# Two kinds of -max delivery, paired exponentials and a new order in an attention and expert layer

### What is the reference?

```python
def attention(x):                     # x: 512 x 128, 16 heads of 8
    q, k, v = x @ Wq.T, x @ Wk.T, x @ Wv.T
    q, k = q * cos + rotate_half(q) * sin, k * cos + rotate_half(k) * sin
    p = softmax(q @ k.T / 8 ** -0.5)  # per head; the scores are multiplied by sqrt(8)
    return concat(p @ v) @ Wo.T

def experts(x):                       # 8 experts of width 176, the best 2 per token
    scores = sigmoid(x @ gate_w.T)
    chosen = top2(scores + expert_bias)
    routed = sum(relu(bf16(s * x) @ up[e]) ** 2 @ down[e] for e, s in chosen)
    return routed + relu(x @ shared_up.T) ** 2 @ shared_down.T

x = layernorm(x + attention(x))
x = layernorm(x + experts(x))
```

### What was edited?

The heads are divided into nine groups instead of eight. The first two groups have two pairs each (the first eight heads together): their -max rows stay in the transposed copy, and each of the four score matmuls of a head is followed by one that multiplies a 36-row matrix of ones and zeros with that copy and adds it in the same PSUM bank. The matrix is loaded from DRAM by two more DMAs. The other groups keep the DMA into `q_op`. Heads 40 to 63 are done in twos: the scores of a pair go to two neighbouring banks, and one activation of 1024 columns takes both exponentials. Some routing steps go from VectorE to GpSimd, and most squares leave GpSimd. All slot tables are new; nine of the ten fills of the attention stage go, and five fills stand behind the last post.

```diff
 PE_SLOT = (      # posts of chunks 0 to 3
-    (141, 148, 161, 165, 171, 178, 191, 190, 179, 207, 210, 212, 215, 214, 221),
-    (160, 172, 174, 177, 184, 193, 202, 204, 197, 217, 213, 220, 223, 228, 232),
-    (173, 185, 189, 192, 201, 206, 209, 219, 216, 227, 230, 226, 231, 233, 236),
-    (205, 208, 203, 211, 218, 222, 225, 229, 224, 234, 237, 235, 238, 239, 240))
+    (146, 150, 151, 156, 163, 169, 181, 172, 177, 194, 197, 190, 193, 200, 206),
+    (157, 159, 168, 171, 176, 180, 189, 183, 185, 201, 204, 192, 202, 207, 211),
+    (162, 167, 170, 173, 178, 188, 191, 196, 186, 208, 210, 209, 212, 215, 217),
+    (179, 184, 182, 187, 195, 198, 199, 205, 203, 213, 216, 214, 219, 218, 220))
 EXP_SLOT = (
-    43, 45, 47, 51, 53, 57, 58, 59, 63, 66, 67, 69, 71, 76, 78, 80, 84, 85, 86, 93, 94, 96, 98, 100, 103, 104, 107,
-    112, 114, 116, 118, 121, 123, 125, 128, 131, 132, 134, 136, 139, 143, 144, 145, 150, 151, 152, 157, 158, 162,
-    163, 164, 169, 170, 175, 176, 180, 181, 182, 186, 187, 188, 194, 195, 196)
+    31, 33, 36, 41, 43, 47, 50, 51, 55, 56, 59, 64, 67, 69, 71, 72, 75, 80, 82, 85, 88, 89, 90, 94, 95, 98, 101,
+    106, 107, 113, 114, 117, 120, 123, 124, 128, 131, 132, 137, 139, 141, NEVER, 142, NEVER, 144, NEVER, 145,
+    NEVER, 149, NEVER, 152, NEVER, 154, NEVER, 155, NEVER, 160, NEVER, 161, NEVER, 165, NEVER, 166, NEVER)
 VALUES_SLOT = (
-    62, 75, 81, 89, 108, 117, 126, 140, 146, 155, 166, 167, 183, 198, 199, 200)
+    54, 63, 76, 93, 102, 110, 118, 127, 135, 143, 147, 153, 158, 164, 174, 175)
 PE_NEG_SLOT = (
-    31, 49, 74, 90, 109, 127, 147, 168)
+    26, 35, 46, 62, 79, 103, 119, 136, 148)
+NEG_GROUPS = (
+    (0, 2, True), (2, 2, True), (4, 4, False), (8, 4, False), (12, 4, False), (16, 4, False), (20, 4, False),
+    (24, 4, False), (28, 4, False))
+FIRST_PAIR, N_PAIRS, BY_PRODUCT = range(3)
 DVE_SPLIT_SLOT = (
-    NEVER, NEVER, NEVER, 6, 7, NEVER, NEVER, NEVER, 9)
+    NEVER, NEVER, NEVER, 7, 8, NEVER, NEVER, NEVER, 6)
+PAIRED_FROM = 40
 FILL_SLOT = (
-    15, 16, 17, 27, 32, 39, 42, 48, 54, 102)
+    84, 221, 222, 223, 224, 225)
-END_SLOT = 241
+END_SLOT = 226
...
+            for pairs, src in neg_selects.items():
+                for w in range(2):
+                    dst = neg_select[pairs][HALF * w:HALF * w + PRODUCT_ROWS].rearrange("p w j s -> p (w j s)")
+                    sp.dma_start(dst.bitcast(F32), src).then_inc(neg_select_loaded, 16)
...
             def exp_scores(e):
...
                 for t in range(CHUNKS):
-                    m = mm(banks[name][:, P * t:P * (t + 1)], k_op[rows, pair, P * t:P * (t + 1)],
-                           q_op[rows, pair, P * c:P * (c + 1)], start=True, stop=True)
+                    dst = banks[name][:, P * t:P * (t + 1)]
+                    m = mm(dst, k_op[rows, pair, P * t:P * (t + 1)], q_op[rows, pair, P * c:P * (c + 1)],
+                           start=True, stop=not by_product)
+                    if by_product:
+                        m = mm(dst, neg_select[pairs][product_rows, w, j, :], negrow[g][product_rows, :],
+                               start=False, stop=True)
                 m.then_inc(exp_filled, 1)
                 pending[name][probs_ready] = e + 1
 
+            def exp_scores_of_two(e):
...
+                first = EXP_BANK[e]
+                wait_two(first)
+                for t in range(CHUNKS):
+                    for w in range(2):
+                        rows = slice(HALF * w, HALF * w + EXP_ROWS)
+                        m = mm(two_banks[first][:, w, P * t:P * (t + 1)], k_op[rows, pair, P * t:P * (t + 1)],
+                               q_op[rows, pair, P * c:P * (c + 1)], start=True, stop=True)
+                        if t == CHUNKS - 1:
+                            m.then_inc(exp_filled, 1)
+                two_read_by(first, probs_ready, e + 2)
...
+            def probabilities_of_two(e):
+
+                act.wait_ge(exp_filled, e + 2)
...
+                nc.scalar.activation(probs[:, q % PROB_RING, e % QUAD:e % QUAD + 2, :], two_banks[EXP_BANK[e]], ACT.Exp,
+                                     scale=SCALE).then_inc(probs_ready, 2)
```

More of the change, by code:

```diff
@@ L76 @@
-(G_POW, G_ROUND, G_SHSQ, G_SQ0, G_SQ1, G_SQ2, G_SCORE2, G_POW2) = range(8)
+ D_U, D_OT, D_SH, D_RELU0, D_RELU1, D_RELU2, D_SQ0, D_SQ1, D_SQ2, D_MUL0, D_MUL1, D_STATS2, D_AGGR2, D_OUT, D_X1T) = range(28)
+(G_POW, G_ROUND, G_SHSQ, G_SQ0, G_SQ1, G_SQ2, G_SCORE2, G_POW2, G_GDEN, G_BIASED, G_PICKED, G_GATE2, G_SHIFT, G_SHIFT2) = range(14)
 NEVER = -1
 PE_SLOT = (
[4 rows of a table removed]
[4 rows of a table added]
 ACT_SLOT = (
[L84 to L87, removed]
+    (41, 67, NEVER, 75, 77, NEVER, 84, NEVER, 80, NEVER, 78, NEVER, NEVER, NEVER, NEVER),
+    (55, 71, NEVER, 82, 83, NEVER, 89, 85, 88, NEVER, NEVER, NEVER, 93, NEVER, NEVER),
+    (NEVER, NEVER, 81, 87, NEVER, NEVER, 90, 92, 86, 98, 99, 94, 100, NEVER, NEVER),
+    (79, NEVER, 91, 95, 97, NEVER, 96, 104, 101, 103, 105, 102, NEVER, NEVER, NEVER))
@@ L88 @@
 DVE_SLOT = (
[L89 to L96, removed]
+    (50, 52, 55, 57, 59, 65, 70, NEVER, 74, 77, 78, NEVER, NEVER, NEVER, NEVER, NEVER, NEVER, 69, NEVER, 82, NEVER,
+     85, 91, 95, 104, 105, 115, 60),
@@ L97 @@
+    (56, 58, 64, 66, 71, 80, 81, NEVER, 90, 93, 94, NEVER, NEVER, NEVER, NEVER, NEVER, NEVER, NEVER, NEVER, 89, 88,
+     NEVER, 98, 102, 108, 111, 118, 73),
+    (61, 62, 67, 68, 72, NEVER, 92, NEVER, 96, 99, 100, NEVER, NEVER, 54, 63, 86, NEVER, NEVER, NEVER, NEVER,
+     NEVER, NEVER, 107, 109, 113, 114, 119, NEVER),
+    (75, 76, 83, 84, 87, NEVER, 97, NEVER, 101, 103, 106, NEVER, NEVER, NEVER, 79, NEVER, NEVER, NEVER, NEVER,
+     NEVER, NEVER, NEVER, 110, 112, 116, 117, 120, NEVER))
 POOL_SLOT = (
-    (15, 16, 24, 19, 21, NEVER, 22, 32),
@@ L99 @@
-    (17, 18, NEVER, NEVER, 25, NEVER, 26, 33),
-    (20, 23, NEVER, NEVER, NEVER, 29, 30, 34),
-    (27, 28, NEVER, 31, NEVER, NEVER, NEVER, 35))
+    (15, 16, 24, NEVER, NEVER, NEVER, 19, 44, NEVER, 20, 23, 26, NEVER, NEVER),
+    (17, 21, 25, NEVER, NEVER, 30, NEVER, 45, NEVER, 29, 32, 35, NEVER, NEVER),
+    (18, 22, 36, NEVER, NEVER, NEVER, NEVER, 46, 28, 33, 39, 40, NEVER, NEVER),
+    (27, 31, 42, NEVER, NEVER, NEVER, 37, 47, 34, 38, 41, 43, NEVER, NEVER))
 MAX_SLOT = (
[3 rows of a table removed]
[3 rows of a table added]
 REDUCE_SLOT = (
-    10, 11, 12, 13, 15, 16, 17, 18, 20, 21, 22, 23, 24, 26, 27, 28, 30, 31, 32, 33, 34, 36, 37, 38, 40, 41, 42, 43,
@@ L122 @@
 PE_NEG_SLOT = (
-    31, 49, 74, 90, 109, 127, 147, 168)
+    26, 35, 46, 62, 79, 103, 119, 136, 148)
 ACT_NEG_SLOT = (
-    9, 16, 26, 34, 44, 52, 62, 71)
+    9, 14, 19, 24, 33, 45, 51, 59, NEVER)
+DVE_NEG_SLOT = (
+    NEVER, NEVER, NEVER, NEVER, NEVER, NEVER, NEVER, NEVER, 53)
+NEG_GROUPS = (
+    (0, 2, True), (2, 2, True), (4, 4, False), (8, 4, False), (12, 4, False), (16, 4, False), (20, 4, False),
+    (24, 4, False), (28, 4, False))
+FIRST_PAIR, N_PAIRS, BY_PRODUCT = range(3)
+GROUP_OF = tuple(g for g, group in enumerate(NEG_GROUPS) for _ in range(group[N_PAIRS]))
@@ L127, with neg_rows @@
+PRODUCT_ROWS = 36
+def neg_rows(g):
+    return PRODUCT_ROWS if NEG_GROUPS[g][BY_PRODUCT] else 4 * NEG_GROUPS[g][N_PAIRS]
 (H_REST0, H_REST1, H_QA, H_QB, H_K00, H_K01, H_K02, H_K1, H_K2, H_K3, H_Q0, H_Q1, H_Q2, H_Q3) = range(14)
 PE_PLACE_SLOT = (
-    6, 5, 8, 11, 7, 9, 10, 12, 20, 23, 35, 26, 30, 38)
+    6, 5, 8, 11, 7, 9, 10, 12, 15, 18, 28, 24, 21, 39)
 (C_QA, C_QB, C_K0, C_K1, C_K2, C_K3, C_K4, C_Q0, C_Q1, C_Q2, C_Q3, C_V) = range(12)
 ACT_PLACE_SLOT = (
-    2, NEVER, 3, 4, 5, 6, 7, 11, 8, 10, 12, 1)
+    2, 4, 3, NEVER, 5, 6, 7, 11, 10, 8, 16, 1)
@@ L133 @@
 DVE_PLACE_SLOT = (
-    NEVER, 8, NEVER, NEVER)
+    NEVER, NEVER, NEVER, 9)
 (S_ROPE_Q, S_REM_Q, S_THIRD_Q, S_THIRD_K, S_TURN_REST, S_ROPE_REST, S_REM_REST, S_THIRD_REST, S_IDENT) = range(9)
 DVE_SPLIT_SLOT = (
-    NEVER, NEVER, NEVER, 6, 7, NEVER, NEVER, NEVER, 9)
+    NEVER, NEVER, NEVER, 7, 8, NEVER, NEVER, NEVER, 6)
 POOL_SPLIT_SLOT = (
-    7, 8, 9, NEVER, NEVER, 10, 12, 13, NEVER)
+    6, 8, 9, NEVER, NEVER, 10, 11, 12, NEVER)
 WEIGHTS_SLOT = (
-    NEVER, 6, 11, 14)
+    NEVER, 7, 13, 14)
@@ L170, in build_layer @@
 def build_layer(nc, x_t, rope, consts, w_qkv, w_o, gate_w, bias, up_main, up_tail, down_main, down_tail,
-                sh_up, sh_down, out):
+                sh_up, sh_down, neg_selects, out):
     with ExitStack() as ctx:
@@ L204, in build_layer @@
         v_op = sb("v_op", [P, CHUNKS, HEADS, VCOLS])
-        negmax = sb("negmax", [P, 2, 2, NEG_PARTS, UNIT_PAIRS])
-        negrow = sb("negrow", [NEG_PARTS * UNIT_HEADS, 2, P], BF16)
+        negmax_all = [sb(f"negmax{g}", [P, neg_rows(g)]) for g in range(len(NEG_GROUPS))]
+        negmax = [a[:, 0:4 * group[N_PAIRS]].rearrange("p (w n j) -> p w n j", w=2, n=NEG_PARTS)
+                  for a, group in zip(negmax_all, NEG_GROUPS)]
+        negrow = [sb(f"negrow{g}", [P, P], BF16) for g in range(len(NEG_GROUPS))]
```

(184 more changed lines are left out.)

53 lines of the change are left out of this document (30 added, 23 removed), and 33 rows, old and new, of tables (EXP_BANK, MAX_SLOT, PROBS_SLOT, home).

### What does the profiler show before the change?

How to read it: one execution, slowest core, us unless ns; L and a number is a source line. 1 busy time by engine, 2 the same in 40 slices (tenths; PEclk the granted TensorE clock), 3 DMA queues, 4 the chain that set the end, 5 groups by cost and what they waited for, 6 DMA issues and landing times.

```text
span 87.0 us, 2883 instructions; the slowest of 8 cores (84.3 to 87.0 us)
## 1 busy us (share of the span) xinstructions
PE 79.7 (92%) x1193; PEld 54.1 (62%) x1193; DVE 67.0 (77%) x138; ACT 57.9 (67%) x119; POOL 24.6 (28%) x56
## 2 busy tenths in 40 slices
PE   5999999999999899969989998999999999999910
PEld 1255554223446567637776676887789898988800
DVE  0032599999999999998999959745389877769970
ACT  0620039596799768988899689759998557897000
POOL 7994005950000000000000000033119483424670
PEclk9999999999999999999999999999999999999995
DMA  0878900282000000000000000000000000000013
GB/s 2 287 117 81 159 8 0 24 123 27 2 0 2 8 0 2 8 6 0 9 0 2 11 0 2 8 0 2 8 0 8 0 0 0 0 8 0 0 39 86
DMA packets 3280, 2.25 MB, mean 26 GB/s; under 512 B 1404, under 2 KB 2732, under 8 KB 3268
## 3 DMA queue, kind: packets, MB, share of 16 engines
q0 software_dynamic: 848, 0.75, 7.4%
q1 hardware_dynamic: 2096, 0.94, 4.2%
q10 hardware_dynamic: 324, 0.38, 1.5%
HBM read 2.53 MB, written 0.26 MB: 32 GB/s over the span
## 4 chain that ended last, share of the span: by engine, by line
PE 56%; DVE 29%; ACT 3%; issue 3%; DMA 3%; POOL 2%; POOLq 1%; SPq 1%
DVE negmax L908 22%; PE rear_ps L583 13%; PE rear_ps L593 5%; PE exp_ps L568 4%; PE max_ps L705 4%; PE max_ps L543 3%; DMA q_op<-negrow 3%; ACT probs L779 3%; PE rear_ps L568 2%; PE max_ps L605 2%; PE max_ps L649 2%; PE max_ps L646 1%; POOL rstd L1044 1%; PE exp_ps L661 1%; PE max_ps L661 1%
## 5 line engine op out<-in xcount | busy, mean ns | idle before, releaser
L908 DVE TENSOR_REDUCE negmax<-max_ps 128x2 f32<-128x1024 f32 x32 | 37.0, 1218 | 0.4 <-PE max_ps L543 0.3
L779 ACT ACTIVATE probs<-exp_ps 128x512 f32<-128x512 f32 x46 | 25.8, 599 | 1.8 <-PE exp_ps L568 1.5
L583 PE MATMUL rear_ps<-probs,v_op 128*32 128x128 f32 x512 | 16.7, 275 | 0.1
L543 PE MATMUL max_ps<-k_op,q_op 48*128 48x512 bf16 x64 | 15.7, 384 | 1.0 <-DVE negmax L908 0.9
L568 PE MATMUL exp_ps<-q_op,k_op 50*128 50x128 bf16 x184 | 14.4, 217 | 0.1
L583 PEld LDWEIGHTS rear_ps<-probs,v_op 128*32 128x32 f32 x512 | 13.2, 109 | 1.9 <-issue 1.0
L1041 POOL TENSOR_SCALAR veps<-mv 128x1 f32<-128x1 f32 x8 | 1.5, 190 | 42.2 <-DVE mv L927 42.0
L779 ACT ACTIVATE probs<-rear_ps 128x512 f32<-128x512 f32 x18 | 10.8, 602 | 3.3 <-PE rear_ps L568 2.2
L568 PEld LDWEIGHTS exp_ps<-q_op,k_op 50*128 50x128 bf16 x184 | 9.8, 94 | 3.2 <-ACT probs L779 1.2
L543 PEld LDWEIGHTS max_ps<-k_op,q_op 48*128 48x128 bf16 x64 | 4.4, 93 | 6.2 <-issue 3.5
L568 PE MATMUL rear_ps<-q_op,k_op 50*128 50x128 bf16 x72 | 7.0, 217 | 0.5 <-DMA q_op<-negrow 0.5
(11 more groups left out here) (176 smaller groups left out, 148.9 us busy)
## 6 DMA issues: line engine op xcount, KB each, us to landing
xt<-in_x_t SPq DMA_DIRECT2D x1, 256.0 KB, 3.6
wqkv_sb<-in_w_qkv ACTq DMA_DIRECT2D x1, 256.0 KB, 3.7
upm<-in_up_main POOLq DMA_DIRECT2D x1, 256.0 KB, 6.8
dnm<-in_down_main POOLq DMA_DIRECT2D x1, 256.0 KB, 4.2
q_op<-negrow SPq DMA_DIRECT2D x16, 2.0 KB
out_y<-y_out SPq DMA_DIRECT2D x4, 64.0 KB, 1.6
shup_sb<-in_sh_up SPq DMA_DIRECT2D x1, 128.0 KB, 4.2
upt<-in_up_tail POOLq DMA_DIRECT2D x1, 128.0 KB, 6.0
```

What stands on the lines that cost most here:

```text
L543: mm(banks[name], q_op[rows, pair, P * c:P * (c + 1)], k_op[rows, pair, :], start=True, stop=True)\
L583: m = mm(pv_ps[VCOLS * j:VCOLS * (j + 1), P * a:P * (a + 1)], v_op[:, t, UNIT_HEADS * a + QUAD * parity + j, :], probs[:, q % PROB_RING, j ...
L779: nc.scalar.activation(probs[:, q % PROB_RING, e % QUAD, :], banks[EXP_BANK[e]], ACT.Exp, scale=SCALE)\
L908: nc.vector.tensor_reduce(negmax[:, u % 2, :, 0, pp], max_ps[:, 2 * (n % 2):2 * (n % 2) + 2, :], AX.X, ALU.max, negate=True).then_inc(max_ ...
```

### How long did it take before?

| what | value |
|---|---|
| three runs | 88.46, 89.86 and 96.18 us, median 89.86 us |
| the profiled execution's own time | 88.76 us |
| its span on the slowest core | 87.0 us (84.3 to 87.0 us over the cores) |
| TensorE busy | 79.7 us, 92% of the span, 1193 matmuls |
| VectorE busy | 67.0 us, 77% |
| ScalarE busy | 57.9 us, 67% |
| GpSimd busy | 24.6 us, 28% |
| chain that ended last, by engine | TensorE 56%, VectorE 29%, ScalarE 3%, DMA 3% |

### What was predicted before the run?

VectorE's row maxima bound it until about 55 us, then TensorE; +0.2 us of late work, a start perhaps 0.7 us earlier and 0.5 us fewer waits gave about 1 us off 88.5 to 88.8: 87.5 us, range 85.2 to 89.6.

### Did it help?

Change in run time: +6.6%.

| what | before | after |
|---|---|---|
| executions compared | 88.46, 88.99, 89.86 us | 94.23, 95.18 us |
| ratio, 95% interval | | 1.066 (1.060 to 1.072): slower |
| the profiled execution's own time | 88.76 us | 95.18 us |
| its span on the slowest core (over the cores) | 87.0 us (84.3 to 87.0) | 93.4 us (89.4 to 93.4) |
| mean granted TensorE clock over the cores | 0.986 to 0.993 | 0.899 to 0.925 |

Executions in which the cores of one die ran far slower than those of the other, at a lower clock (94.8 us and more of the kernel before, 99.1 and 100.1 us of the changed one), are left out of every comparison here; the raw median of the changed kernel is 97.13 us with them.

The account below looks back on a forecast made before the run.

Parts of the forecast that it names:

- the nine fills that go give back about as much: TensorE's total: removing nine fills returns about the 1.7 us that the 32 products cost, so the total hardly moves.
- what TensorE has left behind the last row maximum: After about 54.5 us: 16 heads, 5 value steps, 59 posts instead of 14, 6, 56; +0.2 us.
- the head start: Way to the first exponentials: without the 2.29 us DMA, its issue and two maxima, they can start about 5 us sooner.
- Row maxima, then TensorE, are the bound: VectorE's row maxima fill the time from 15.17 to about 55 us; then TensorE is busy up to 80.13 us.
- The products were sized right: On TensorE: 32 added matmuls, four of that kind taking 0.21 us, so about 1.7 us.
- Pairs buy little: ScalarE keeps idle time, so paired exponentials alone buy little; paired banks and lighter VectorE work may save 0.5 us.
- The risk named for the slower side: Behind the last value step: 45 posts instead of 40, adding 2 us or more, giving 90.8 us; chance of slower 0.18.

### Why was the prediction wrong?

The forecast was no clear change, 87.5 us in a range of 85.2 to 89.6 us. The executions took 94.2 and 95.2 us, 6.6% more than before.

**The main cause is TensorE's clock, and the fills that were taken away had held it.** The failed step is the one that put the nine fills down as pure cost ("the nine fills that go give back about as much" as the products take); the clock stood in no term of the sum. They are matmuls on zeros, and their results are read by nobody; they use all 128 rows of the array among matmuls of 32 and 48 rows. Without them the granted clock falls on all eight cores between 18 and 21 us from 1.00 to 0.50, that is from 2.4 to 1.2 GHz, and stays there for some 13 to 17 us. The stretches show it plainly: 1.00, 0.54, 0.50, 0.50, 0.76, 1.00 from 15 to 45 us on the slowest core. The two tests that matter agree. With nine such fills of 128 rows (the wide ones below) put back alone, the changed kernel kept a mean clock of 0.993 or more and took 91.0 us, 3.7 us less. From the start of the first row maximum to the end of the last its slowest core then took 40.1 us instead of 43.8 us, just these 3.7 us. With the fills taken out of the old kernel alone, its clock fell in the same part and it took 92.7 us at best instead of 88.6 to 89.9 us. And with fills of 48 rows, the cores of one execution that kept the clock spanned 85.7 to 87.9 us, and the two that lost it 91.5 and 91.7 us; from their first row maximum to the end of the last they took 38.4 and 44.9 us.

Nothing in the table of busy times gives this away: on the slowest core TensorE was busy 5.00 of 5 us before the clock fell. The Trainium skill's page TensorE: Matmul & The Clock Gate, Part 1, "What's actually happening", has two states of the clock, the lower one by default, and has them set by how busy the engine has been. The trace agrees that there are two levels, 1.00 and 0.50; a busy row of 5.00, measured here, did not keep the upper one. The same page of the Trainium skill, Part 3, on packing small matmuls, says that a matmul of fewer than 128 rows or columns leaves most of the array idle. That bears on the matmuls of 32 and 48 rows ahead of the fall; and 48-row fills in place of 128-row ones left one, two and four of eight cores at the lower clock in three executions. Why the wide fills hold the clock on all of them stays open beyond that: the narrow ones also ran side by side with the score matmuls, so that rows and time changed together.

**Second failed step: what TensorE has left behind the last row maximum.** It was set at 16 heads, 5 value steps and 59 posts after the change, against 14, 6 and 56 before, a difference of 0.2 us. That took TensorE to be at slot 148 when the row maxima end. With the fills back it is inside the value step of slot 143 then, at 55.26 us: it had started slot 141, the first paired heads, only at 54.18 us, when the last row maximum but one had given its two banks back. So it had 20 heads, about 6.4 value steps and all 60 posts behind that point; the old kernel had 13 heads, 6 value steps and 56 posts. TensorE took 28.7 us instead of 25.6 us for it, some 3 us more where 0.2 were forecast. By the 0.21 us of a head and the 1.01 us of a value step, some 0.30 us remain for a post on both sides (an estimate by division; the prediction's 0.27 us had no row behind it), and seven heads, 0.4 value steps and four posts more are 3.1 us. The same 28.6 us stand behind the last row maximum in the changed kernel without the fills, so this part does not depend on the clock.

With the wide fills back, the row maxima ended where they did before (55.26 and 55.22 us) and the tail from the last `routed` on was 0.9 us shorter (5.3 instead of 6.2 us), so 2.2 us of the 3 us stay in the span: 89.2 against 87.0 us. This is the 2.5% that the wide fills do not bring back. Part of it is the price of these fills: on cores that kept the clock with 48-row fills at the same places the row maxima took 38.4 us instead of 40.1 us, since VectorE waited 0.7 us for TensorE there and 2.2 us with the wide ones. There the sum is 1.7 us won, 3 us lost and, on the cores with the clock up to the end, 0.9 us won, 0.4 us in all. Undoing the pairs moved the time by 0.3 us, and products over zeros added to the old kernel cost about 1 us on cores that kept their clock. Fills at the places of the old ones were not tried.

**Third: the head start was too large.** The first exponentials were to start about 5 us sooner, since a DMA of 2.29 us, its issue and two row maxima left their way. They start at 22.8 us instead of 23.8 us; from the first row maximum that is 7.2 us instead of 8.7 us, and 7.7 us with the wide fills back. The transposed maxima were ready for ScalarE at 19.9 us instead of 20.3 us, because TensorE takes its work in the order of the program and has the selections of the next heads ahead of the transpose (those of 18.64 us on ahead of the transpose of 19.63 us); and each early head now takes eight matmuls instead of four.

**What held.** Row maxima, then TensorE, are the bound on both sides. The products were sized right: at the full clock each starts some 0.06 us behind the matmul ahead of it, 1.9 us in all where 1.7 were forecast. Pairs buy little, 0.3 us against 0.5 forecast together with lighter VectorE work. The risk named for the slower side, too many posts behind the last value step, was real: 14.8 us from the end of the last value step to the last `routed` instead of 12.1 us, 2.7 us where 2 or more were named. So 2.7 of the 3 us above lie behind the last value step. With the clock held by the wide fills the time was 91.0 us, 1.4 us above the range; the lower clock adds the other 3.7 us.

### What carries over to other kernels?

Before matmuls that compute nothing are counted as a gain when they go, look at what else TensorE does around them and how many rows of the array it uses, and then at the granted clock of that stretch after the change: here nine matmuls on zeros, put back, took 3.7 us off the time. A TensorE busy for 5.00 of 5 us was no sign here that the clock was safe. And where work is reordered, count what is left behind the last wait from the slot that the engine really stands at, which is the one that a trace shows at that time, and not the one whose input comes last. The end of a stage is read from the engine's own timeline: the chain of waits may leave it one instruction earlier.

### What did the hardware show that was not expected?

TensorE's clock fell to 0.50 while the engine was busy for 0.91 to 1.00 of every microsecond. The stretches of 1 us on core 4 of the changed kernel:

```profile
18.00:19.00 1.00, 0.99 (x12) 0.34 (x8) 1.00 (x2) 1.00 (x2) 1.00 (x2) 1.00 0.00 0
19.00:20.00 1.00, 1.00 (x8) 0.31 (x4) 1.00 (x3) 0.34 (x2) 0.14 (x1) 1.00 1.03 86
20.00:21.00 1.00, 0.91 (x7) 0.31 (x6) 1.00 (x2) 0.88 (x2) 0.00 (x0) 0.68 1.12 188
21.00:22.00 1.00, 1.00 (x9) 0.41 (x6) 0.52 (x3) 0.58 (x1) 0.00 (x0) 0.50 0.94 103
...
36.00:37.00 1.00, 1.00 (x24) 1.00 (x27) 1.00 (x2) 0.82 (x3) 0.00 (x0) 0.50 0.00 0
37.00:38.00 1.00, 1.00 (x24) 0.73 (x18) 0.53 (x1) 0.40 (x1) 0.00 (x0) 0.79 0.01 2
```

A burst of DMA falls on the same microseconds, but the kernel with its fills back has such bursts too (0.36 of the DMA engines from 15 to 20 us, 0.22 from 20 to 25 us) and keeps its clock; so did a core with 48-row fills at 0.60 from 15 to 20 us. The clock rose again behind the first value steps, which use all 128 rows and start at 32.26 and 36.14 us on this core. Cores of one execution can differ: with 48-row fills two lost the clock and six kept it, with the same instructions.
